# Attention B: ratings of odd tiles as two 32-row products, with a second copy of the keys' leading part, and one of them issued before the spread

## The diff under test

A third tile, `k2`, holds a second copy of the keys' leading part, on partitions 32 to 63, loaded by one more transfer per head. For odd tiles, the rating of keys 0 to 511 uses rows 0 to 31 (`qs` with `ks`), and that of keys 512 to 1023 uses rows 32 to 63 (`qs` with `k2`). Both are products of the leading parts alone; even tiles keep the 96 rows. The rating of tile 1 two units ahead is issued before the spread of the next unit, where it stood behind it. The rated maximum only shifts the exponents.

```diff
+        k2 = st.sb(s, "b_k2", [P, SLOTS, SEQ], F16)
...
                 if G >= SLOTS:
                     sp.wait_ge(scored, 2 * JB * (G - SLOTS + 1))
+                sp.dma_start(k2[HDB:2 * HDB, slot, :], k_dram[0, G]).then_inc(qk_in[slot], 16)
                 for part in range(3):
...
-                    pe.wait_ge(qk_in[slot], 96 * (u // 2 // SLOTS + 1))
+                    pe.wait_ge(qk_in[slot], 112 * (u // 2 // SLOTS + 1))
...
                 for c in range(2):
-                    last = pe.matmul(max_ps[n % 2][:, c * CH:(c + 1) * CH], qs[0:STACK, slot, cols],
-                                     ks[0:STACK, slot, c * CH:(c + 1) * CH], start=True, stop=True)
+                    if n % 2:
+                        rows, keys = slice(c * HDB, (c + 1) * HDB), (ks, k2)[c]
+                    else:
+                        rows, keys = slice(0, STACK), ks
+                    last = pe.matmul(max_ps[n % 2][:, c * CH:(c + 1) * CH], qs[rows, slot, cols],
+                                     keys[rows, slot, c * CH:(c + 1) * CH], start=True, stop=True)
                 last.then_inc(rated, 1)
...
                 times_v(u - 1, 1)
+                rate(TILES * (u + 2) + 1)
                 spread_max(u + 1)
-                rate(TILES * (u + 2) + 1)
                 scores(u, 6)
                 scores(u, 7)
```

## What the kernel has to compute

```python
q = (x @ Wq.T).reshape(b, t, 8, 32)
kv_latent = x @ Wkv_down.T
k = (kv_latent @ Wk_up.T).reshape(b, t, 8, 32)
v = (kv_latent @ Wv_up.T).reshape(b, t, 8, 32)
attn = softmax(einsum('bqhd,bkhd->bhqk', q, k) * 32 ** -0.5, axis=-1)
out = einsum('bhqk,bkhd->bqhd', attn, v).reshape(b, t, 256) @ Wo.T
```

## Where the time went without the edit

| | before |
|---|---|
| median of 3 runs (lowest, highest), us | 2247.91 (2245.67, 2252.61) |
| profiled execution: own time, span, us | 2249.5, 2247.7 |
| mean granted TensorE clock, share of full | 0.981 |
| busy share of the span: PE, DVE, ACT, POOL | 93%, 85%, 77%, 39% |
| attention B's units (first to last rating), us from the start | 1667.0 to 2102.7 |
| busy in 1800 to 1900 us: PE, DVE, ACT, POOL, us | 100.00, 80.85, 75.36, 79.29 |
| granted clock in 1800 to 1900 us | 1.00 |

### Its profile

How to read it: one execution, slowest core, us unless ns; L and a number is a source line. 1 busy time by engine, 2 the same in 40 slices (tenths; PEclk the granted TensorE clock), 3 DMA queues, 4 the chain that set the end, 5 groups by cost and what they waited for, 6 DMA issues and landing times. The chain is left out here.

```text
span 2247.7 us, 62135 instructions
## 1 busy us (share of the span) xinstructions
PE 2099.7 (93%) x24904; PEld 1428.6 (64%) x24904; DVE 1919.2 (85%) x2618; ACT 1734.8 (77%) x3070; POOL 877.0 (39%) x953
## 2 busy tenths in 40 slices
PE   6799999999999999999999999968779999999877
PEld 4467776777767777777777767754435656566644
DVE  6899999999999999999999999957678788887684
ACT  3789998999989999999999999942357777777532
POOL 4333323333223333333233233233017777777540
PEclk9999999999999999999999999988989999999988
DMA  3799999999999999999999999940141111111001
GB/s 102 119 197 195 195 196 185 195 193 193 193 194 197 194 197 195 191 197 189 198 194 191 194 192 194 197 83 1 35 137 31 30 31 33 34 32 35 9 1 38
DMA packets 1097040, 303.81 MB, mean 135 GB/s; under 512 B 1070256, under 2 KB 1090096, under 8 KB 1096496
## 3 DMA queue, kind: packets, MB, share of 16 engines
q1 hardware_dynamic: 1095888, 299.36, 76.5%
q10 hardware_dynamic: 864, 0.47, 0.1%
HBM read 20.83 MB, written 10.49 MB: 14 GB/s over the span
## 5 line engine op out<-in xcount | busy, mean ns | idle before, releaser
L453 DVE SCALAR_TENSOR_TENSOR a_parts<-a_probs,a_parts 128x1024 f16<-128x1024 f32 x512 | 659.1, 1287 | 79.4 <-ACT a_parts L405 78.7
L364 PE MATMUL a_out_ps<-a_vs,a_pT 128*128 128x128 f16 x4096 | 712.2, 219 | 4.7 <-DMA a_pT<-a_parts 4.6
L366 PE MATMUL a_out_ps<-a_vs,a_pT 128*128 128x128 f16 x4096 | 712.2, 219 | 0.0
L368 PE MATMUL a_out_ps<-a_vs,a_pT 128*128 128x128 f16 x4096 | 712.2, 219 | 0.0
L397 ACT ACTIVATE a_probs<-a_score_ps,a_negmax 128x1024 f32<-128x1024 f32 x512 | 571.4, 1116 | 94.1 <-DVE a_negmax L447 86.6
L447 DVE TENSOR_REDUCE a_negmax<-a_score_ps 128x1 f32<-128x1024 f32 x512 | 622.1, 1215 | 11.0 <-PE a_score_ps L350 7.2
L507 POOL TENSOR_TENSOR a_weighed<-a_own_out,wpost 128x256 f32<-128x256 f32 x256 | 247.1, 965 | 961.3 <-DVE a_parts L453 956.0
L405 ACT ACTIVATE a_parts<-a_probs 128x1024 f16<-128x1024 f32 x512 | 540.3, 1055 | 31.8 <-DMA a_pT<-a_parts 31.0
L364 PEld LDWEIGHTS a_out_ps<-a_vs,a_pT 128*128 128x128 f16 x4096 | 400.8, 98 | 64.8 <-ACT a_own_out L415 4.1
L366 PEld LDWEIGHTS a_out_ps<-a_vs,a_pT 128*128 128x128 f16 x4096 | 400.8, 98 | 59.5
L346 PE MATMUL a_score_ps<-kh,a_qs 128*128 128x512 f16 x1024 | 390.2, 381 | 42.3 <-ACT a_probs L397 34.9
(11 more groups left out here) (221 smaller groups left out, 2262.9 us busy)
## 6 DMA issues: line engine op xcount, KB each, us to landing
a_pT<-a_parts SPq DMA_TRANSPOSE x512, 5.0
b_qs<-q_parts SPq DMA_DIRECT2D x96, 64.0 KB, 1.9
b_ks<-k_parts SPq DMA_DIRECT2D x96, 64.0 KB, 1.9
q_parts<-b_parts SPq DMA_DIRECT2D x32, 128.0 KB, 1.9
k_parts<-b_parts SPq DMA_DIRECT2D x32, 128.0 KB, 1.9
x<-x_dram SPq DMA_DIRECT2D x4, 512.0 KB, 7.6
a_rope<-rope_dram SPq DMA_DIRECT2D x1, 2048.0 KB, 10.4
out_dram<-x SPq DMA_DIRECT2D x4, 512.0 KB, 5.4
```

The costliest lines, as they stand in the source:

```text
L364: pe.matmul(out[:, 0:D], hi, vs[:, b, 0, j, :], start=j == 0, stop=False, skip_group_check=True)
L366: pe.matmul(out[:, 0:D], hi, vs[:, b, 1, j, :], start=False, stop=False, skip_group_check=True)
L368: last = pe.matmul(out[:, 0:D], lo, vs[:, b, 0, j, :], start=False, stop=j == JB - 1, skip_group_check=True)
L453: dve.scalar_tensor_tensor(out=parts[:, T % RING_P, 1, :], in0=probs[:, T % RING_P, :], scalar=PSCALE, in1=parts[:, T % RING_P, 0, :], op0 ...
```

## Expected

The prediction took TensorE to bound the stage, busy throughout at 6.84 us a unit. Its terms, +0.24 - 0.09 = +0.15 us a unit, gave about +9 us over 64 units: 2257 us, range 2240 to 2272.

## Measured

Change in run time: +0.51%.

| | before | after |
|---|---|---|
| median of 12 runs each, us | 2248.56 | 2260.54 |
| range, us (one disturbed run of after, 5414.61, left out) | 2245.67 to 2252.83 | 2251.95 to 2264.05 |
| ratio, 95% interval | | 1.0051 [1.0041, 1.0061] |
| profiled execution: own time, span, us | 2249.5, 2247.7 | 2255.3, 2253.5 |
| first to last rating of attention B, us | 1667.0 to 2102.7 (435.7) | 1663.0 to 2106.8 (443.8) |

By the ratio of the runs the change makes the kernel slower by 0.51%, 11.5 us of 2248.56 (9.2 to 13.7 by the interval); the medians lie 12.0 us apart. In the two traces, attention B grew by 8.1 us and the tail by 1.7. The first rating came 4.0 us earlier after the change, so the spans differ by 5.8 us only; it comes anywhere between 1662.5 and 1669.4 us in the eight traces of this document, with 1663.0 and 1669.4 in two of the same kernel.

What follows compares the result with a forecast made beforehand.

Steps and rivals of the forecast that it cites:

- The two 32-row products overlap, about 0.25 us instead of 0.44: Odd rating after the sums' products: its two 32-row products were expected to overlap, taking about 0.25 us instead of 0.44.
- Going back to all rows costs a second switch of about 0.10 us: Behind the odd rating: a second switch of tile shape, back to all rows, was booked at 0.10 us.
- The gain at tile 3 is 0.09 us a unit: Odd rating after the sums' products: 0.44 - 0.25 - 0.10 booked as a gain of 0.09 us; later scores and exponentials move up.
- The copy of the shift is 0.24 us later, and the next unit's second score with it: Rating ahead of the spread: ScalarE keeps the shift some 0.24 us later, delaying the load of the next unit's second score equally.
- Net +0.15 us a unit, +9 us: Both places in a unit together: +0.24 - 0.09 = +0.15 us a unit, about +9 us over 64 units.
- The seventh load per head, of the keys' copy, costs nothing outside the start: Loading of the keys' copy: the seventh load per head was said to cost nothing outside the start.

## Afterwards

### Why the prediction was right, and where its terms were off

The kernel became slower by 0.51% [0.41%, 0.61%], 2260.54 us against 2248.56 in the median. The main cause is the order: with the rating of tile 1 issued ahead of the spread, the spread starts 0.33 us later in every unit, and ScalarE's copy of the shift, the exponential behind it and the load of the next unit's second score follow 0.22 us later. With only that order undone, and pairs and copy kept, the kernel took 2246.48 us, 14 us less than the change; with only that order, and neither pairs nor copy, it took 2268.62 us, 19 us more than the kernel before beside it.

Point by point:

- *The two 32-row products overlap, about 0.25 us instead of 0.44.* They do, and by more than that: both start at the same recorded moment, 1856.62 us in the unit looked at, and the next work starts 0.31 us after them, a switch of tile shape included. The Trainium skill, in "TensorE: Matmul & The Clock Gate", section "Part 3: Packing small matmuls — row/col tiling", says that small products at different tile positions run concurrently in the array; the trace agrees, with both starts at 1856.62 us.
- *Going back to all rows costs a second switch of about 0.10 us.* It does: a 512-column product takes 0.215 us in this stage (two 96-row ratings from 1857.38 to 1857.81), so if the pair takes the time of one product, 0.31 holds about 0.10 for the switch. Between the pair and the spread it is 0.32 us (1859.79 to 1860.11), while with the order alone the 96-row rating ahead of the spread took 0.44, its two products' time, with no such switch. The 0.10 us shows at the next weight load: behind the pair the load, itself 0.11 us for two, starts with its product at 1856.93, where behind the 96-row rating of the kernel before it started 0.21 us ahead (1856.33 for 1856.54). "TensorEngine Tiling (Array Packing)" in the Trainium skill, section "Key Properties", says that changing the tiling mode drains TensorE; the trace agrees in that a gap of 0.1 us stands behind both pairs of a unit.
- *The gain at tile 3 is 0.09 us a unit.* This term was too small: I booked 0.25 us for a pair that takes 0.21, and the place gained 0.12. With the old order a unit took 6.73 us instead of 6.84, the same with tile 3 alone as a pair as with both, so tile 1's pair gained nothing. Its place is held by ScalarE's chain: the load behind it waits for the exponential, which waits for the copy of the shift, and with the old order that load came 2.33 us after the first product of the sums, against 2.34 before.
- *The copy of the shift is 0.24 us later, and the next unit's second score with it.* It was 0.22, and the load of that score likewise. What TensorE saved there was lost in this wait, as expected: it now waits 0.2 us in each unit for ScalarE's exponential, a wait that the kernel before doesn't have.
- *Net +0.15 us a unit, +9 us.* The step that missed is this sum: a unit grew by 0.108 us, 6.9 us in all. The time rose by 11.5 us, so that the total came near is in part luck: the sum was 2 to 3 us too high in the units and had nothing for the start and the tail, which cost about as much. In a second set of runs the same kernel lost 0.40%, 9 us.
- *The seventh load per head, of the keys' copy, costs nothing outside the start.* With the copy loaded and not used, the ratio was 1.0001 [0.9987, 1.0015], and a unit took 6.84 us as before. At the start it costs about half a microsecond: TensorE's idle time ahead of the first rating is 8.36 us before and 8.97 after the change.

What the sum didn't have lies at the start of attention B and behind its last rating: it put both at nothing, without a reason. At the start the granted clock rises from 1.2 to 2.4 GHz 18.9 us after the first rating instead of 12.6, and the stretch from the first to the last rating grew by 8.1 us, 1.2 more than the units. With the first four units rated over 96 rows, and all else as in the change, the clock rises early again and that stretch takes 1.8 us less than in the change run beside it. In the tail, behind the last rating, the change has one more spell at 1.2 GHz of some 3.4 us: the starts of the output projection's products take 15.9 us instead of 14.3, which is the tail's 1.7 us but for 0.1. The kernels with pairs and the old order lose there too (146.7 to 147.4 us in all four traces with pairs from the start, 144.3 to 145.1 in the four others), beside a gain in time of only 3.1 us with both pairs and 1.6 with tile 3's alone, where their units gain 7.3; both intervals include no gain at all.

With 6.9 us in the units, 1.2 at the start, 1.7 in the tail and 0.6 ahead of the first rating, the traces place 10.4 us of the loss, inside its interval of 9.2 to 13.7. Two ends stay open. The time of the kernel with the late pairs, 2257.41 us, can't be told from the 2258.28 of the change beside it, so the cost of the late rise is seen in traces alone; and what brings on the spells at the lower clock in the tail isn't shown.

### What to carry to other kernels

An engine that is busy throughout can still share the path with a chain on another engine: before moving work ahead of an instruction, look at what waits for that instruction's result, and with how little slack (here an engine that came to its copy with no idle time noted lost 0.22 of the 0.33 us by which its input moved). Work saved on the busy engine counts only where its successor isn't held by something else: of two equal savings in a unit, one gave 0.11 us and the other nothing. Narrow row tiles that ran side by side saved the whole second product here, 0.215 us, and the added change of tile shape took back 0.1 us of it; that they would pay more between neighbours of their own shape, or with longer products, follows from these numbers but wasn't tried. And a gain per unit is not the gain of the launch: with the old order 7.3 us in the units became 3.1 and 1.6 us in time, while in the traces the clock rose later at the stage's start and stood lower in the tail.

### What the runs showed of the hardware that was not expected

Two 32-row products of 512 columns on neighbouring row groups start at the same recorded moment, and the next work over all rows starts 0.31 us behind them, where two 96-row products took 0.44: read from these rows, the time of one product, 0.215 us, and 0.10 us at the change of tile shape. In this stage the full clock came 18.9 to 19.0 us after the first rating in the four traces with such pairs in the first units, and 12.1 to 12.6 us after it in the four without; in the 12 us from the first rating on TensorE was busy for 9.3 us before the change and 8.3 after it. A spell of some 3.4 us at 1.2 GHz in the output projection lengthened it from 14.3 to 15.9 us, in both traces of the change.
